# Experts' 640 rows divided 512 + 128 instead of 320 + 320 for the first layer of a mixture of experts

**Trace summary.** The page is one execution under the profiler, slowest core; times in us unless marked ns, Lnnn a source line. Parts: engine busy times, 40 slices in busy tenths (PEclk is TensorE's granted clock), DMA queues, the critical chain, the costliest instruction groups (busy, mean ns, idle before and its releaser), DMA issues.

```text
span 997.0 us, 18433 instructions
## 1 busy us (share of the span) xinstructions
PE 965.5 (97%) x6562; PEld 889.4 (89%) x6566; DVE 665.6 (67%) x1207; ACT 474.4 (48%) x883; POOL 487.5 (49%) x419
## 2 busy tenths in 40 slices
PE   8999999999999999999999998889999999999985
PEld 6999999888999888999888998779999999999972
DVE  4566656688656589656799768885656665556536
ACT  4545443352333342333343445736665665666522
POOL 7677754343324473424474436502536554565463
PEclk9999999999999999999999999999999999999997
DMA  8776666675445454447454542700432423233054
GB/s 278 254 238 220 215 218 228 210 230 176 162 151 170 147 190 140 168 141 242 148 194 134 169 168 91 267 26 25 145 101 98 143 90 122 98 121 114 13 192 170
DMA packets 90804, 159.72 MB, mean 160 GB/s; under 512 B 9278, under 2 KB 41314, under 8 KB 90722
## 3 DMA queue, kind: packets, MB, share of 16 engines
q1 hardware_dynamic: 84130, 138.58, 42.4%
q0 software_dynamic: 6592, 20.08, 5.7%
HBM read 113.91 MB, written 45.76 MB: 160 GB/s over the span
## 4 chain that ended last, share of the span: by engine, by line
PE 81%; DVE 9%; POOL 4%; issue 2%; SPq 2%; DMA 1%; ACT 1%; DVEq 0%; POOLq 0%; ACTq 0%
PE proj_ps L895 22%; PE y_ps L1105 12%; PE val_ps L907 8%; PE y_ps L942 7%; PE proj_ps L1098 7%; PE mixed_ps L929 5%; PE score_ps L919 4%; PE mixed_ps L1098 4%; PE score_ps L1098 4%; PE val_ps L1105 2%; PE turn_ps L956 2%; POOL gated L759 1%; DVE den L1536 1%; POOL slot_rows L711 1%; DMA wo_stage<-in_wout 1%
## 5 line engine op out<-in xcount | busy, mean ns | idle before, releaser
L895 PE MATMUL proj_ps<-x,w_both 128*128 128x512 f32 x1152 | 293.0, 398 | 1.8 <-POOL w_both L654 1.0
L895 PEld LDWEIGHTS proj_ps<-x,w_both 128*128 128x128 f32 x1152 | 207.2, 188 | 40.1 <-POOL w_both L654 1.5
L756 POOL TENSOR_TENSOR sq_sum<-sq_sum,square 128x512 f32<-128x512 f32 x64 | 83.0, 1298 | 248.5 <-ACT square L1227 248.5
L1786 DVE TENSOR_TENSOR hid<-full,hid 128x320 fp32r<-128x320 f32 (+1 forms) x160 | 110.4, 703 | 97.5 <-ACT hid L1391 96.6
L1105 PE MATMUL y_ps<-w_p,hid 128*128 128x256 f32 x1128 | 149.6, 283 | 2.8 <-DVE hid L1786 2.8
L1105 PEld LDWEIGHTS y_ps<-w_p,hid 128*128 128x128 f32 x1128 | 143.8, 191 | 6.2 <-issue 3.9
L737 POOL TENSOR_TENSOR w_p<-w_stage,w_p 128x512 fp32r<-128x512 f32 x72 | 97.7, 1368 | 105.3 <-ACT w_p L1266 64.2
L1221 ACT ACTIVATE tanh_qk<-proj_ps 128x512 f32<-128x512 f32 x128 | 76.4, 597 | 110.2 <-PE proj_ps L895 110.2
L942 PE MATMUL y_ps<-wo_both,gated 128*128 128x256 f32 (+1 forms) x768 | 106.4, 288 | 2.0 <-POOL gated L759 1.9
L942 PEld LDWEIGHTS y_ps<-wo_both,gated 128*128 128x128 f32 x768 | 97.9, 190 | 8.4 <-POOL gated L759 6.1
L907 PE MATMUL val_ps<-w_both,x 128*128 128x256 f32 x768 | 103.6, 284 | 0.6 <-DVE v_sb L1443 0.5
(11 more groups left out here) (274 smaller groups left out, 1547.0 us busy)
## 6 DMA issues: line engine op xcount, KB each, us to landing
w_both<-w_parts SPq DMA_DIRECT2D x72, 512.0 KB, 4.7
w_stage<-in_w SPq DMA_DIRECT2D x36, 512.0 KB, 4.2
w_parts<-w_both SPq DMA_DIRECT2D x24, 512.0 KB, 4.1
w_both<-w_parts SPq DMA_DIRECT2D x48, 256.0 KB, 3.3
wo_both<-wo_parts SPq DMA_DIRECT2D x24, 512.0 KB, 5.4
w_stage<-in_wp SPq DMA_DIRECT2D x24, 256.0 KB, 4.2
slot_rows<-init_row POOLq DMA_DIRECT2D x8, 650.0 KB, 4.9
rows_in<-slot_rows SPq DMA_DIRECT2D x8, 650.0 KB, 4.2
```

The source lines that it names most:

```text
L895: m = nc.tensor.matmul(proj_ps[bank][:], w_slot[i][:, a:a + HD], x_parts[g][k][:, c, :], start=(n == 0), stop=(n == len(products) - 1))
L1786: v.tensor_tensor(rest, full[k % 4][:, 0:cols.stop - cols.start], lead.bitcast(F32), ALU.subtract) .then_inc(s["hid_rest"], 1)
```

**Old kernel.**

| | before |
|---|---|
| median of 3 runs | 998.19 us (997.65 to 998.47) |
| profiled execution, own time | 999.01 us |
| its span | 997.0 us |
| TensorE matmul busy | 965.5 us (97%) |
| TensorE weight load busy | 889.4 us (89%) |
| VectorE busy | 665.6 us (67%) |
| ScalarE busy | 474.4 us (48%) |
| GpSimd busy | 487.5 us (49%) |
| TensorE on the chain that ended last | 81% |

**Computes.**

```python
cap = max(1, int(T * CAP_FACTOR / E))            # 320
for k in range(K):                                # K = 2
    e = top_i[:, k]
    ...
    buf = jnp.zeros((E, cap, D)).at[e, pos_c].set(xt * keep[:, None], mode='drop')
    h = gelu(jnp.einsum('ecd,edf->ecf', buf, w1) + b1[:, None, :])      # 256 -> 1024
    y = jnp.einsum('ecf,efd->ecd', h, w2) + b2[:, None, :]              # 1024 -> 256
    a = jnp.einsum('ecr,erd->ecd', gelu(jnp.einsum('ecd,edr->ecr', buf, wd)), wu)   # rank 32
    y = y + a
    ...
sh = gelu(xt @ sw1 + sb1) @ sw2 + sb2             # the shared expert, all tokens
sh = sh + gelu(xt @ swd) @ swu
out = out + 0.2 * sh
```

**Patch.** The experts' 640 rows are cut at column 512 (`GT`) instead of column 320 (`CAP`). In all nine slices of each of the eight experts the first cut has 512 columns and the second 128. The cuts of the gelus and of the subtraction go with them. The number of instructions is the same, and nothing else is touched; the shared blocks keep their one cut of 512.

```diff
         def columns(at):
 
-            return [slice(0, CAP), slice(CAP, SLOTS)] if is_expert(at) else [slice(0, GT)]
+            return [slice(0, GT), slice(GT, SLOTS)] if is_expert(at) else [slice(0, GT)]
```

**Effect.** The kernel now needs 2.1% more time.

The kernel with the cut at 512 takes 1018.96 us (1018.37 to 1019.43) against 998.33 us for the kernel before in the same comparison: ratio 1.0208, 95% interval 1.0192 to 1.0223, slower by 20.6 us. The difference is clear of zero, and its interval takes in 2%. Its profiled execution took 1018.59 us with a span of 1016.6 us.

What follows compares the result with a forecast made beforehand. TensorE's issue time was taken to bound the experts' part: 432 matmul pairs going from 293 to about 333 ns add 17 us, all on the path. Predicted 1015 us, range 1004 to 1068.

Steps and rivals of the forecast that it cites:

- 128 moved columns do not hide a weight load: Experts' short matmuls: loading fresh 128x128 weights sets a floor that 256 columns hide and 128 do not; +17 us.
- TensorE's issue time as the bound: Experts' part, about 720 to 960 us: TensorE busy 40.00 of every 40 us at full clock, so it sets the end.
- ScalarE and VectorE do not show: Experts' part: both busy 24 to 27 us of 40, so gelus and subtraction may shift between slices unseen.
- The floor: Short 128-column matmul: 99 to 111 ns set by the weight load, instead of about 65 ns by its columns.
- The size: Experts' part: 432 pairs of matmuls, each 40 ns longer, give +17 us, all on the path.
- the pair of one long and one short matmul: Experts' 512+128 columns: 228 + 99 to 111 ns, about 333 ns, against 293 for 320+320.
- The low end: Lower figure for the short matmul: 99 ns each, from 8 one-column matmul records taking 0.79 us.
- The costlier rival: Short matmul pays plain f32's two records, 222 ns: +157 ns a pair, +68 us, 1066 us; chance three in ten.
- The rival on the other side: Experts' short matmuls: 4-byte weights of this format load in under 65 ns, time stays 998 us; same given 0.08.

**Why the prediction was right, and what its size missed.**

**Main cause.** The prediction's step was that 128 moved columns do not hide a weight load. Right, and it is the main cause of the 20.6 us: each of these matmuls waits for its own weights, whose loads of 128x128 values of 4 bytes start 110 ns apart, while 128 moved columns take about 60 ns. A 512-column and a 128-column matmul then take 230 + 110 = 340 ns where two of 320 took 293, and 432 such pairs make 20.3 us. Shown by halving the weight columns of these matmuls alone, which took the kernel from 1018.96 to 1000.95 us with the moved columns, the instruction count, the gelus and the subtractions unchanged; and by the starts of the loads, 0.11 us apart with 128 weight columns and 0.06 with 64.

**What bounds the experts' part.** The prediction took TensorE's issue time as the bound, as it is busy 40.00 of every 40 us at full clock. Right: after the change it is so as well, only with 282 to 287 matmuls in place of 308, and the stretch grew from 252.20 to 272.95 us, all of the loss.

**ScalarE and VectorE do not show.** Right: a cut into 384 + 256, uneven in its gelus too, though less, but with both widths above the load, took 998.16 us against 998.53 for the kernel before; and with the cut at 512 + 128 and its gelus kept, halving the weight columns alone brought 18.0 of the 20.6 us back.

**The floor.** The prediction read it from rows elsewhere in the kernel: matmul records of one single column still took 99 ns with fresh 128x128 weights, transposes of 128 columns 110 ns. It took about 105 ns, between the two. Measured in the group itself it is 110 ns, and it is the same at 192 columns: with the rows cut into 448 + 192 the kernel took 1006.64 us, 8.1 us more than the kernel before, where 203 ns for 448 columns plus 110 against 293 gives 432 x 20 ns = 8.6 us.

**The size.** Forecast +17 us, measured +20.6. The term that was mis-sized is the pair of one long and one short matmul: 333 ns forecast, 340 measured, 110 instead of 105 for the short one and 230 instead of 228 for the long one, and 432 x 7 ns = 3 us. The low end, 99 ns for the one-column matmuls, was 0.79 us of the chain of waits divided by eight. But the chain counts from the end of one matmul to the end of another, and short ones end sooner after their start, so part of their time shows in the group behind. In the kernel before:

```profile
303.94 1.44 PE y_ps L942 x12
305.38 0.79 PE turn_ps L967 x8
306.17 1.53 PE val_ps L907 x12
```

Twelve 256-column matmuls take 1.44 us, but 1.53 behind the eight short ones; 0.79 + 0.09 = 0.88 us, or 110 ns each. The weight loads of these eight start 0.11 us apart too. So the rows at hand gave 110 ns throughout, and 432 x (228 + 110 - 293) ns = 19.4 us.

**The costlier rival** (the short matmul loses the fast f32 format and pays 222 ns, 1066 us, held at three in ten) did not come: each product stays one matmul record, and they follow each other every 110 ns. **The rival on the other side** (weights of this format load in under 65 ns, 998 us) did not come either; it would be true of 2-byte weights, with which the short group took 0.06 us a matmul and the kernel 1000.11 us, and of half as many weight columns.

The Trainium skill, in "TensorE: Matmul & The Clock Gate", section "LDWEIGHTS (loading the stationary operand)", has the load time go by the number of weight columns, not rows, and gives about P / 1.2 ns for P columns; worked out, that is an estimate of 107 ns for 128 columns and 53 for 64. This case's traces agree for 4-byte weights: the loads start 0.11 us apart with 128 columns, 0.06 with 64 (where the moved columns take as long), and 0.11 with 128 columns of only 64 rows. For 2-byte weights the estimate does not hold here: loads of 128 columns start 0.05 to 0.06 us apart, and the measurement decides.

**What to carry to other kernels.**

Where each matmul brings its own 128x128 weights of 4 bytes, each of its records costs about 110 ns here, be it for 192, 128 or one moved column: so divide a row of columns evenly enough that every part covers the load (256 did, 192 did not), and prefer 320 + 320 or 384 + 256 to 512 + 128. One part as wide as can be saves nothing by itself if the remainder is short. To price a shape that the kernel does not have yet, look in its trace for the nearest short matmul with the same kind of weights, a transpose or a one-column sum, and take the distance between the starts of its weight loads, not its own duration. The chain of waits divided by the count comes out too low for short matmuls (0.62 us for six, 103 ns), unless what the group behind it takes longer is added.

**What the runs showed of the hardware.**

- A change of the contraction from 128 rows to 64 and back within one stream of matmuls costs time here: some 0.34 us for each group of six, with the weight loads idle for 0.36 us on the way in. Done 72 times it made the kernel 23 us slower than with 128 rows, though it was less work. The Trainium skill, in "TensorEngine Tiling (Array Packing)", section "Key Properties", says that switching the tiling mode drains TensorE; the idle time of 0.36 us and the added time fit this but do not show it, as with 2-byte operands in the short matmuls the loads were idle for 0.27 us at no such cost. With 64 weight columns and all 128 rows no such idle time was seen: the group and the 12 matmuls behind took 0.36 + 1.49 us, against 0.81 + 1.62 with 64 rows.
- Behind a group of short matmuls the first full load of 4-byte weights seems to be uncovered too: 12 matmuls of 256 columns took 1.49 us instead of 1.44, both with 64 weight columns and with 2-byte operands ahead of them. That leaves about 2 us of the loss even where the short matmuls themselves are back at their columns.
